# First attention: key chunks 0 and 1 of group 0 projected with fourfold weights instead of placed by DMA, group 0's weights loaded alone, biases on ScalarE's queue

**Profile.** The page is one execution under the profiler, slowest core; times in us unless marked ns, Lnnn a source line. Parts: engine busy times, 40 slices in busy tenths (PEclk is TensorE's granted clock), DMA queues, the critical chain, the costliest instruction groups (busy, mean ns, idle before and its releaser), DMA issues. The chain is left out here.

```text
span 660.3 us, 15436 instructions; the slowest of 8 cores (655.6 to 660.3 us)
## 1 busy us (share of the span) xinstructions
PE 606.0 (92%) x5582; PEld 360.3 (55%) x5582; DVE 457.2 (69%) x1084; ACT 457.9 (69%) x1302; POOL 292.8 (44%) x437
## 2 busy tenths in 40 slices
PE   5679999999999978789999999999999999999777
PEld 3434332452222245357777767777777777777535
DVE  3478999889788664567666767665767676675456
ACT  2379999899999954366666757574757667667334
POOL 2102215234545400346556564748576768644204
PEclk9899999999999999989999999999999999999879
DMA  6325840000000000100000001000000000000000
GB/s 109 84 63 128 257 97 7 1 2 2 1 1 1 1 1 1 37 1 1 2 1 1 2 1 34 2 2 1 2 1 6 17 22 2 1 2 2 1 1 17
DMA packets 25729, 15.21 MB, mean 23 GB/s; under 512 B 14387, under 2 KB 23477, under 8 KB 25526
## 3 DMA queue, kind: packets, MB, share of 16 engines
q1 hardware_dynamic: 25654, 14.22, 8.7%
HBM read 10.67 MB, written 0.26 MB: 17 GB/s over the span
## 5 line engine op out<-in xcount | busy, mean ns | idle before, releaser
L791 ACT ACTIVATE a_e<-a_score,a_neg_max 128x256 f32<-128x256 f32 (+1 forms) x416 | 189.9, 625 | 17.1 <-DVE a_neg_max L886 16.9
L1677 DVE TENSOR_SCALAR_CACHE_REDUCE a_e<-a_score,mask_fill 128x577 f32<-128x577 f32 (+1 forms) x128 | 131.7, 1047 | 46.6 <-PE a_score L1460 46.6
L886 DVE TENSOR_REDUCE a_neg_max<-a_score 128x2 f32<-128x512 f32 (+1 forms) x208 | 136.8, 683 | 35.2 <-PE a_score L688 34.0
L1621 POOL TENSOR_SCALAR a_e<-a_e,a_recip 128x1601 f32<-128x1601 f32 x64 | 102.1, 1606 | 125.2 <-DVE a_recip L1689 125.2
L791 ACT ACTIVATION_READ_ACCUMULATOR a_e<-a_score,a_neg_max 128x1 f32 (+1 forms) x416 | 132.8, 358 | 0.0
L1524 ACT ACTIVATE a_eT<-a_bank 128x512 f32<-128x512 f32 (+1 forms) x160 | 77.7, 534 | 44.3 <-PE a_bank L1425 44.2
L1531 ACT ACTIVATE a_e<-a_e,a_least 128x1601 f32<-128x1601 f32 x64 | 103.7, 1622 | 1.6 <-DVE a_least L1684 1.6
L1425 PE MATMUL a_bank<-ident,a_e 128*128 128x128 f32 (+1 forms) x832 | 99.6, 276 | 3.1 <-POOL a_e L1621 3.0
L1437 PE MATMUL a_bank<-a_eT,v 128*64 128x128 f32 (+1 forms) x1664 | 98.0, 275 | 0.7 <-DVE a_eT L1653 0.7
L1437 PEld LDWEIGHTS a_bank<-a_eT,v 128*64 128x64 f32 (+1 forms) x1664 | 90.2, 137 | 13.8 <-issue 12.7
L1425 PEld LDWEIGHTS a_bank<-ident,a_e 128*128 128x128 f32 (+1 forms) x832 | 89.6, 140 | 7.5 <-issue 3.6
(11 more groups left out here) (219 smaller groups left out, 667.7 us busy)
## 6 DMA issues: line engine op xcount, KB each, us to landing
a_k_op<-a_k_parts SPq DMA_DIRECT2D x28, 100.1 KB, 2.2
a_mask_i<-in_mask_BxSxS_ik SPq DMA_DIRECT2D x2, 1089.0 KB, 9.5
a_mask_i<-in_mask_BxSxS_ik SPq DMA_DIRECT2D x2, 512.0 KB, 7.0
a_ctx_rows<-in_ctx SPq DMA_DIRECT2D x2, 512.0 KB
a_wkv_in<-in_L_xattn_Wkv SPq DMA_DIRECT2D x1, 1024.0 KB
a_ctx_rows<-in_ctx SPq DMA_DIRECT2D x2, 256.0 KB, 3.9
a_wq_in<-in_L_xattn_Wq SPq DMA_DIRECT2D x1, 512.0 KB
a_w_e_in<-in_L_ffn_ew SPq DMA_DIRECT2D x1, 512.0 KB
```

What stands on the lines that cost most here:

```text
L791: ex = nc.scalar.activation(e[n % SLOTS][0:r, i, :], score[w % SCORES][0:r, i % 2, :], ACT.Exp, bias=neg_max[n % SLOTS][0:r, i:i + 1], acc ...
L886: nc.vector.tensor_reduce(neg_max[n % SLOTS][0:r, w % 2 * 2:w % 2 * 2 + 2], score[w % SCORES][0:r, :, :], AX.X, ALU.max, negate=True).then ...
L1621: nc.gpsimd.tensor_scalar(x, x, recip[u % SLOTS][:, 0:1], 1.0, ALU.mult, ALU.mult).then_inc(s_norm, 1)
L1677: nc.vector.tensor_scalar(e[u % SLOTS][:, w], taken(i, half), sh.mask_fill[:, b * QT + q:b * QT + q + 1], None, ALU.add, ALU.min, accum_ou ...
```

**Timings so far.**

| | us |
|---|---|
| median of 3 runs | 660.5 |
| profiled execution, its own time | 662.06 |
| span of the core shown (core 3, the slowest) | 660.3 |
| spans of the 8 cores | 655.6 to 660.3 |
| busy, TensorE / VectorE / ScalarE / GpSimd | 606.0 / 457.2 / 457.9 / 292.8 |

**Reference program.**

```python
def _L0_xattn_ref(query, key, value, mask, Wq, bq, Wk, bk, Wv, bv, Wo, bo):
    Q = jnp.einsum('bsd,hdk->bhsk', query, Wq) + bq[None, :, None, :]
    K = jnp.einsum('bsd,hdk->bhsk', key, Wk) + bk[None, :, None, :]
    V = jnp.einsum('bsd,hdk->bhsk', value, Wv) + bv[None, :, None, :]
    scores = jnp.einsum('bhqk,bhsk->bhqs', Q, K) * SCALE        # SCALE = 1/8
    scores = jnp.where(mask[:, None, :, :] == 0, MASK_FILL, scores)
    soft = jax.nn.softmax(scores, axis=2)                       # over the queries
    out = jnp.einsum('bhqs,bhsv->bhqv', soft, V)
    concat = out.transpose(0, 2, 1, 3).reshape(query.shape[0], query.shape[1], -1)
    return concat @ Wo.T + bo
x = x + _L0_xattn_ref(_layernorm(x), ctx_1024, ctx_1024, mask_BxSxS2_ik1, ...)
```

**Change tried.** Wk and Wq of group 0 are loaded ahead of the other heads' (which follow behind the context rows). GpSimd repeats group 0's key weights four times; a job `kd` projects chunks 0 and 1 with them, so that PSUM holds the four copies, ScalarE writes all four as high parts into the score operand and VectorE overwrites copies 1 and 3 with the low parts. Only chunks 2 and 3 of group 0 are placed by DMA. The ordinary `k` jobs of chunks 0 and 1, needed for groups 1 to 3, move to units 5 and 8. The biases come by eight DMAs on ScalarE's queue (and one on SyncE's), which removes the transposition of the query biases. The matmuls that keep TensorE busy ahead of the first scores go from 22 to 6. Three repetitions of the query weights on GpSimd move behind the first `place_q`.

```diff
--- before.py
+++ after.py
@@ -208,18 +208,19 @@
 
     SLOTS, SCORES, LAG, PV_LAG, AHEAD = 5, 5, 2, 4, 2
     W = HG * DK
-    K0_PLACED = tuple((c,) for c in range(NC))
-
-
-    lead_in = [("ctxT", 0, 0), ("bias",), ("k", 0, 0), ("q", 0, 0), ("mask", 0, 0), ("ctxT", 0, 1)]
+    K0_DIRECT = (0, 1)
+    K0_PLACED = tuple((c,) for c in range(len(K0_DIRECT), NC))
+
+
+    lead_in = [("ctxT", 0, 0), ("kd", 0, 0), ("q", 0, 0), ("mask", 0, 0), ("ctxT", 0, 1)]
     at = {u: [] for u in range(UNITS)}
 
     def place(job, b, u):
         at[b * U + u].append(job)
 
-    for u, job in ((0, ("k", 0, 1)), (1, ("mask", 0, 1)), (2, ("v", 0, 0)), (3, ("ctxT", 0, 2)), (4, ("v", 0, 1)),
-                   (5, ("k", 0, 2)), (6, ("mask", 0, 2)), (6, ("ctxT", 0, 3)), (7, ("k", 0, 3)), (8, ("q", 0, 1)),
-                   (9, ("v", 0, 2)), (10, ("mask", 0, 3)), (11, ("v", 0, 3))):
+    for u, job in ((0, ("kd", 0, 1)), (1, ("mask", 0, 1)), (2, ("v", 0, 0)), (2, ("ctxT", 0, 2)), (3, ("k", 0, 2)),
+                   (4, ("v", 0, 1)), (5, ("ctxT", 0, 3)), (5, ("k", 0, 0)), (6, ("mask", 0, 2)), (7, ("k", 0, 3)),
+                   (8, ("k", 0, 1)), (9, ("v", 0, 2)), (9, ("q", 0, 1)), (10, ("mask", 0, 3)), (11, ("v", 0, 3))):
         place(job, 0, u)
     for g in range(2, G):
         place(("q", 0, g), 0, NT * g - 6)
@@ -264,8 +265,9 @@
         wo_wide = sb("wo_wide", [P, G, HG, 32])
         wo_T = sb("wo_T", [P, G, P])
         bk_col = sb("bk_col", [P, 1])
-        bq_in = sb("bq_in", [G, W])
-        bq_rows = sb("bq_rows", [G, CP, W])
+        bk_rep = sb("bk_rep", [P, 1])
+        bq_raw = sb("bq_raw", [P, G])
+        wk_rows = sb("wk_rows", [D, CP, W])
         bq_cols = sb("bq_cols", [P, G])
         head_rows = sb("head_rows", [P, HG])
         bv_all = sb("bv_all", [P, P])
@@ -308,7 +310,14 @@
         s_x = sem("x_in")
         s_wk = sem("k_weights_in")
         s_wq = sem("q_weights_in")
-        s_b = sem("qk_biases_in")
+        s_wk_head = sem("k_weights_group0_in")
+        s_wq_head = sem("q_weights_group0_in")
+        s_b = sem("k_biases_in")
+        s_bk_rep = sem("k_biases_group0_in")
+        s_bq_in = sem("q_biases_in")
+        s_wk_rows = sem("wk_rows_written")
+        s_kd = sem("k_direct_first_lo_ready")
+        s_kd_hi = sem("k_direct_hi_ready")
         s_wv = sem("v_weights_in")
         s_wo = sem("output_weights_in")
         s_late = sem("later_weights_in")
@@ -319,7 +328,7 @@
         s_stats = sem("x_stats_done")
         s_const = sem("const_steps")
         s_wq_rows = sem("wq_rows_written")
-        s_bq = sem("bq_rows_written")
+        s_bq = sem("bq_cols_written")
         s_zero = sem("vn_zeroed")
         s_wide = sem("wo_wide_steps")
         s_id = sem("ident_steps")
@@ -398,12 +407,14 @@
             sp.dma_start(sh.resid[:, :, :], a["x"].rearrange("b (q p) d -> p (b q) d", p=P)).then_inc(s_x, 16)
             load_ctx(0)
             with nc.allow_non_contiguous_dma(reason="narrow weights, once"):
-                sp.dma_start(w_in[:, 1, :, :], Wk.rearrange("h d k -> d h k")).then_inc(s_wk, 16)
-                sp.dma_start(w_in[:, 0, :, :], Wq.rearrange("h d k -> d h k")).then_inc(s_wq, 16)
-                sp.dma_start(bq_in[:, :], bq.rearrange("(g h) k -> g (h k)", g=G)).then_inc(s_b, 16)
-                sp.dma_start(bk_col[:, :], bk.rearrange("h (k o) -> (h k) o", o=1)).then_inc(s_b, 16)
+                sp.dma_start(w_in[:, 1, 0:HG, :], Wk[0:HG].rearrange("h d k -> d h k")).then_inc(s_wk_head, 16)
+                sp.dma_start(w_in[:, 0, 0:HG, :], Wq[0:HG].rearrange("h d k -> d h k")).then_inc(s_wq_head, 16)
             load_mask(0, slice(0, BANK), s_mask_head)
             load_ctx_rest(0)
+            with nc.allow_non_contiguous_dma(reason="narrow weights, once"):
+                sp.dma_start(w_in[:, 1, HG:, :], Wk[HG:].rearrange("h d k -> d h k")).then_inc(s_wk, 16)
+                sp.dma_start(w_in[:, 0, HG:, :], Wq[HG:].rearrange("h d k -> d h k")).then_inc(s_wq, 16)
+                sp.dma_start(bk_col[:, :], bk.rearrange("h (k o) -> (h k) o", o=1)).then_inc(s_b, 16)
             with nc.allow_non_contiguous_dma(reason="narrow weights, once"):
                 sp.dma_start(w_in[:, 2, :, :], Wv.rearrange("h d k -> d h k")).then_inc(s_wv, 16)
                 sp.dma_start(bv_all[:, :], bv.rearrange("(o h) k -> o (h k)", o=1).to_broadcast([P, P])).then_inc(s_wv, 16)
@@ -420,6 +431,7 @@
                     sp.wait_ge(s_filled, jobs.filled(("ctxT", 0, NC - 1)))
                     load_ctx(1)
                     load_ctx_rest(1)
+            wait_emptied(sp, ("k", 0, 1))
             for g in range(1, G):
                 place_k(0, g, 0, SK, s_k[g])
             sp.dma_start(wo_in[:, :], Wo).then_inc(s_wo, 16)
@@ -454,14 +466,15 @@
             pool.wait_ge(s_id, 2)
             nc.gpsimd.tensor_scalar(sh.ident_bf[:, :], sh.ident[:, :], 1.0, 1.0, ALU.mult, ALU.mult).then_inc(s_id, 1)
 
-            pool.wait_ge(s_b, 32)
-            nc.gpsimd.tensor_scalar(bq_rows[:, :, :], bq_in[:, :].unsqueeze(1).to_broadcast([G, CP, W]), 0.125, 1.0,
-                                    ALU.mult, ALU.mult).then_inc(s_bq, 1)
-            pool.wait_ge(s_wq, 16)
-            for g in range(G):
-                src = w_in[:, 0, g * HG:(g + 1) * HG, :].rearrange("d h k -> d (h k)")
-                nc.gpsimd.tensor_scalar(wq_rows[:, g, :, :], src.unsqueeze(1).to_broadcast([D, CP, W]), 0.125, 1.0,
-                                        ALU.mult, ALU.mult).then_inc(s_wq_rows, 1)
+            def repeated(dst, which, g, scale, s):
+                src = w_in[:, which, g * HG:(g + 1) * HG, :].rearrange("d h k -> d (h k)")
+                nc.gpsimd.tensor_scalar(dst, src.unsqueeze(1).to_broadcast([D, CP, W]), scale, 1.0,
+                                        ALU.mult, ALU.mult).then_inc(s, 1)
+
+            pool.wait_ge(s_wk_head, 16)
+            repeated(wk_rows[:, :, :], 1, 0, 1.0, s_wk_rows)
+            pool.wait_ge(s_wq_head, 16)
+            repeated(wq_rows[:, 0, :, :], 0, 0, 0.125, s_wq_rows)
             for x in vn:
                 nc.gpsimd.memset(x[:, :, :], 0.0).then_inc(s_zero, 1)
             nc.gpsimd.memset(wo_wide[:, :, :, :], 0.0).then_inc(s_wide, 1)
@@ -581,6 +594,9 @@
             pool.wait_ge(s_const, 1)
             place_q(("q", 0, 0))
             pool.wait_ge(s_zero, SLOTS)
+            pool.wait_ge(s_wq, 16)
+            for g in range(1, G):
+                repeated(wq_rows[:, g, :, :], 0, g, 0.125, s_wq_rows)
             for n in range(UNITS):
                 b, u = divmod(n, U)
                 scaled_v(n)
@@ -632,17 +648,22 @@
                             mm = nc.tensor.transpose(turned[0:r, at_:at_ + P], fill[:, q, s0:s0 + r], sh.ident_bf[:, :])
                 elif j[0] == "q":
                     _, b, g = j
-                    pe.wait_ge(s_wq_rows, G)
+                    pe.wait_ge(s_wq_rows, g + 1)
                     pe.wait_ge(ln.s_out, 1)
                     mm = nc.tensor.matmul(bk_[:, 0:SQ], wq_rows[:, g, :, :].rearrange("d c w -> d (c w)"),
                                           sh.xnT[:, b * SQ:(b + 1) * SQ], start=True, stop=True)
-                elif j[0] == "bias":
-                    pe.wait_ge(s_bq, 1)
-                    mm = nc.tensor.transpose(bk_[:, 0:G], bq_rows[:, :, :].rearrange("g c w -> g (c w)"), sh.ident[0:G, 0:G])
+                elif j[0] == "kd":
+                    _, b, c = j
+                    s0, r = CH[c]
+                    wait_emptied(pe, ("ctxT", b, c))
+                    pe.wait_ge(s_wk_rows, 1)
+                    mm = nc.tensor.matmul(bk_[:, 0:r], wk_rows[:, :, :].rearrange("d c w -> d (c w)"),
+                                          ctxT[b][:, s0:s0 + r], start=True, stop=True)
                 elif j[0] == "k":
                     _, b, c = j
                     s0, r = CH[c]
                     wait_emptied(pe, ("ctxT", b, c))
+                    pe.wait_ge(s_wk_head, 16)
                     pe.wait_ge(s_wk, 16)
                     mm = nc.tensor.matmul(bk_[:, 0:r], w_in[:, 1, :, :].rearrange("d h k -> d (h k)"),
                                           ctxT[b][:, s0:s0 + r], start=True, stop=True)
@@ -671,7 +692,10 @@
                 s0, r = KT[t]
                 if t == 0:
                     pe.wait_ge(s_qop, HG * (q_jobs.index(("q", b, g)) + 1))
-                if b == g == 0 and t in [4 * chunks[0] for chunks in K0_PLACED]:
+                if b == g == 0 and t in [4 * c for c in K0_DIRECT]:
+                    pe.wait_ge(s_kd, t // 4 + 1)
+                    wait_emptied(pe, ("kd", 0, t // 4))
+                elif b == g == 0 and t in [4 * chunks[0] for chunks in K0_PLACED]:
                     pe.wait_ge(s_k0[[4 * chunks[0] for chunks in K0_PLACED].index(t)], 16 * CP)
                 elif t == 0:
                     pe.wait_ge(s_k[g], 16 * CP * (b + 1 if g else 1))
@@ -710,7 +734,7 @@
             ln.tensor(pe)
             for j in lead_in[1:]:
```

(38 more changed lines are left out.)

**Estimate beforehand.** The prediction took the third tile's maximum, behind the second mask transfer, to set the start, with all later stages shifting along: -4.4 us there plus 1.1 us added projection work gives -3.3 us, so 657.2 us, range 654.3 to 659.8.

**After the run.** The kernel now needs 0.57% more time.

The changed kernel takes 664.21 us (median of 4 runs, 663.4 to 665.36), the kernel before 660.83 us beside it: ratio 1.0057, 95% interval 1.0043 to 1.0071. It is slower by 3.4 us by the medians and by 3.8 us by the ratio, where 3.3 us less was forecast. In some executions of any of these kernels the cores of one die show a lower granted clock and take longer; every ratio in this document compares the other executions alone, while a median is over all of them.

A forecast was written before the change was run, and what follows sets the result against it.

The forecast's parts named there:

- The first scores: Kernel start: with chunks 0 and 1 off the placing transfers' path, first score matmul at 16 to 18 us, against 25.60 us.
- The keys read as ready in fp16 by 15.5 us: Kernel before: keys were in fp16 by 15.5 us, yet the first score matmul started only at 25.60 us.
- The second mask transfer: Mask chunk 1's data, issued at 16.19 us and needing up to 8.6 us, land at about 25 us.
- The third tile's maximum: VectorE, after mask fill and direct chunk 1: starts at about 27.2 us against 31.59 us, 4.4 us earlier.
- The two 32-row halves of the low parts: VectorE, direct chunk 1, ahead of the third tile's maximum: 0.75 us each if a width of 512 sets the time.
- The two doubled key projections: Chunks 0 and 1 again for groups 1 to 3: 2 x 0.69 us ScalarE, 2 x 0.75 us VectorE; 1.1 us charged.
- The rival given for a slower result: Moved weights push mask rest to 29 us or later; gain vanishes, added 1.5 us stays: 662 us; slower 0.07.

**Why the prediction was wrong.**

**The main cause.** The change was forecast 3.3 us faster and came out 3.4 to 3.8 us slower, since it set the jobs that prepare keys, values and mask so close in the first 12 units (a unit is one key tile of one group of heads) that they wait for their two shared PSUM banks. The new order of the jobs that both kernels have, put alone into the kernel before, makes it 0.48% slower (ratio 1.0048, 1.0031 to 1.0065), nearly the 0.57% of the whole change. The key projections of chunks 0 and 1 (512 keys each), which the change does a second time for the other groups, lose as much again by their place in units 5 and 8; there the banks account for about half, as said below. With the jobs set out one to a unit as before, and every other part of the change and all its work kept, the kernel is 0.45% faster than before (ratio 0.9955, 0.9937 to 0.9972).

**The account in three terms.** By the ratios: the earlier start is worth -0.45% (about -3.0 us), the order of the shared jobs +0.47% (from 0.9955 to 1.0002, about +3.1 us, and +0.48% when it was tried alone), the place of the two doubled key jobs in units 5 and 8 +0.55% (from 1.0002 to 1.0057, about +3.6 us). Each ratio has an interval of about 0.0015 to either side. By the starts of the tiles, averaged over the cores, the terms are -2.7 us at the third tile, +1.9 us and +4.6 us between the third and the thirteenth, which add up to the 3.8 us by which the thirteenth comes late. Each account adds up by construction, and the two agree in sign. They do not agree on the order: between the kernel with only the doubled jobs moved and the one with all jobs as before, the thirteenth tile differs by 0.3 us (53.33 against 53.06 us), the total times by 3.1 us. The starts are from one execution of each kernel. The mean span of the 8 cores over all compared executions differs by 2.6 us there (656.2 against 653.5 us), and by 2.7 us when the order alone went into the kernel before (659.5 against 656.7 us), so the order does cost nearly 3 us; why these traces show less is open.

**How the order costs time.** Two banks serve all preparing jobs in turn, so a job needs the bank of the job two places ahead. VectorE empties a bank one unit after the job, behind that unit's maximum. If the job two places ahead stands in the same unit or the one before, TensorE can come to it ahead of VectorE's release, and the next scores, which stand behind the waiting job on TensorE, keep VectorE waiting in turn. The changed kernel has five such places with a bank that VectorE empties. On the core shown, key chunk 2 in unit 3 waited 2.15 us for the emptying of `v`, key chunk 0 in unit 5 1.49 us, the query job in unit 9 0.72 us, mask chunk 3 in unit 10 1.55 us, and context chunk 2 in unit 2 not at all (up to 0.8 us on other cores): 5.91 us together. The kernel before has two such places, 1.30 and 1.55 us. From the third tile to the fifth no doubled job stands, but key chunk 2 was moved there from unit 5: the stretch grew from 4.35 to 7.64 us (7.53 us with the order alone), which is the 2.15 us of its wait and the 1.13 us of its matmuls on TensorE. With the order alone the four tiles behind that stretch gain 2.8 us back (9.05 against 11.85 us), and the last two ahead of the thirteenth lose 1.5 us, as long as the wait of mask chunk 3. The Trainium skill, Perfetto Trace Analysis, Matmuls, advises to rotate independent matmul groups through different PSUM banks so that emptying one overlaps with the next group. The traces agree, with the addition that two banks in rotation did not suffice where jobs stood in the same or adjoining units. The Trainium skill, PSUM — Partial Sum Buffer, Engine vs sequencer instructions, says that the queues of ScalarE and VectorE are strict FIFO and that matmuls start in program order; the scores that stood still behind the key matmul for 2.15 us agree with it.

**Steps that held, or nearly.** The first scores were put at 16 to 18 us and came at 18.79 us on the core shown, 25.60 us before: a little late, and VectorE had waited 2.66 us for the query biases, until 13.9 us. (The keys read as ready in fp16 by 15.5 us were the high part; the low part followed at 16.4 us.) The second mask transfer was expected at about 25 us, and VectorE waited for it until 25.78 us on that core. The third tile's maximum was put at 27.2 us, 4.4 us earlier than before; it came at 28.52 us there, 3.1 us earlier, and at 28.09 us on average, 2.7 us earlier. The forecast had compared with one core, whose start was 0.8 us later than the average. The two 32-row halves of the low parts on VectorE, priced at 0.75 us each, took 1.53 us together.

**The step that failed.** The two doubled key projections were priced by their busy time, 1.38 us on ScalarE and 1.5 us on VectorE, of which 1.1 us were charged because the engines were not full from 40 to 60 us. They cost 4.6 us between the third and the thirteenth tile: these ten tiles took 31.20 us with them, 26.62 us with the doubled jobs left out, and 26.63 us with them placed ahead of it, where VectorE waits for the second mask transfer. In total time that last place may still cost something (ratios 1.0002 with them and 0.9982 without, intervals overlapping). The idle time seen was not free room: engines were waiting for one another. Two waits for a bank come with these jobs on the core shown, 1.49 and 0.72 us, so 2.2 of the 4.6 us; where the rest comes from is not shown. One key job is 1.0 us on TensorE, 0.69 us on ScalarE and 0.74 us on VectorE one after the other, 2.45 us, and two of them 4.9 us, near the 4.6 us; that the length of this chain is the mechanism is argued, not shown, and the doubled jobs were not tried in the busy stretch with their banks free. The new order of the other jobs was in the diff and had no term in the sum at all; it cost 0.48% alone, about half of the loss.

**The rival given for a slower result** was another: that the weights moved behind the context rows would push the second mask transfer to 29 us or later, at 662 us. It did not happen: on the core shown the transfer was there by 25.8 us.

**What does not explain the loss.** A lower granted clock, as fewer matmuls kept TensorE busy ahead of the scores, is a small part at most. Two cores had 0.66 from 35 to 40 us and took 8.0 us for units 4 to 6, where five others took 6.6 us; a core at full clock from 30 us on took 30.6 us for the ten tiles, the mean of all was 31.2 us, so 0.6 of the 6.5 us. The stretch from the third tile to the fifth is as long in the kernel with the order alone, which keeps all 22 of those matmuls. Emptying the banks ahead of the maximum did not bring the time back: ratio 1.001 (0.9989 to 1.0032); it shortened the ten tiles by 2.0 us and made VectorE wait 1.7 to 2.0 us for ScalarE's high part in three key jobs. How much a third bank would give was not tried.

**What to carry to other kernels.**

Idle time in a stretch where engines work in a chain is no free room for more work: before placing a job there, list which buffer it needs, which job held that buffer, and where the release stands in the order of the engine that gives it. With the release one unit later and behind other work, jobs in the unit of the buffer's last user or the next one waited up to 2.15 us here, and jobs two units behind it 1.1 us at most. Put added work where the engines wait for something outside the chain, here a transfer, and try a new order by itself before judging the idea that it came with: the idea here was worth 0.45%, and its schedule cost 1%.

**What the runs showed of the hardware.**

Small transfers issued from ScalarE's queue hold ScalarE's own work. The four query bias transfers, 32 rows of four separate 4-byte values each, took 4.78 us to issue on this core and 2.9 to 5.3 us on the others (core 3 of the changed kernel, ScalarE's queue and ScalarE):

```profile
2.41 0.97 ACTq L784 DMA_DIRECT2D a_bk_rep<-in_L_xattn_bk  x2
3.41 4.78 ACTq L787 DMA_DIRECT2D a_bq_raw<-in_L_xattn_bq  x4
8.24 0.20 ACT L171 ACTIVATE ln_rstd<-ln_rstd 128x4 f32<-128x4 f32 x1 [6.01 <-issue]
```

The square root of the layer norm started at 8.24 us, right behind the last of these issues, though VectorE had its input ready at 5.5 us; in the kernel before the change it started at 5.36 us. The third tile did not wait for this, as VectorE stood waiting for the second mask transfer until 25.78 us. The Trainium skill, DMA: Bandwidth & Descriptors, Issuing engines are not separate DMA queues, says that starting transfers from several engines saves only the time of issuing, as all run on the same 16 engines. In this trace the issuing time was what counted for ScalarE, and it was moved onto an engine with work waiting behind it.
